# Score matmuls of an even and an odd head issued together and alternating, in a fused macaron block kernel

## Chip, cores and metric

One core of a Trainium2 chip runs the kernel. The metric is the device time of one execution in microseconds (us), the median of several.

## What is computed

A batch of 32 sequences of 256 tokens with 128 features goes through half a mixture-of-experts layer, causal attention with 16 heads of 8 features, and half a mixture-of-experts layer again. Cut to what matters:

```python
def attn(x):                       # B, T, D = 32, 256, 128; H = 16 heads, hd = 8
    Q, K, V = (split_heads(x @ W.T + b) for W, b in ((Wq, bq), (Wk, bk), (Wv, bv)))
    scores = einsum('bhid,bhjd->bhij', Q, K) / sqrt(hd)
    delta = t[:, None] - t[None, :]
    scores = where(delta < 0, -inf, scores) + where(delta < 0, 0.0, -delta)
    out = einsum('bhij,bhjd->bhid', softmax(scores), V)
    return merge_heads(out) @ Wo.T + bo

def ffn(x):                        # E = 8 experts, 2 chosen, hidden 256
    gates = softmax over the 2 largest of (x @ Wr + br)
    h = relu(einsum('btd,edh->bteh', x, W1) + b1)
    return einsum('bte,bteh,ehd->btd', gates, h, W2) + gates @ b2

x = x + 0.5 * ffn(layernorm(x))
x = x + attn(layernorm(x))
x = x + 0.5 * ffn(layernorm(x))
```

## The kernel before

The 8192 tokens are cut into 16 chunks of 512 (two sequences each, called b = 0 and 1 below). Every chunk needs 16 tiles of the first experts layer (`up`, three matmuls of 512 columns into `up_ps`, then a ReLU on ACT into `hid`), 16 of `down` (eight matmuls of 128 columns into `down_ps`, added up by DVE, L634) for the first layer and as many for the second, and between them the attention. TensorE is PE below.

A function `steps(c)` writes out the order of the work of one period of 32 slots: in slots 0 to 15 the maxima of the scores of chunk c, in slots 17 to 31 its exponentials, and beside them `up` and `down` tiles of other chunks (the first layer of a later one in slots 0 to 15, the second layer of an earlier one in slots 16 to 31; in the first and last periods there are fewer, spread over every second slot). A slot has three places, 0, 1 and 2: `up`, then half of a `down` tile, then its other half. All engines walk through the same list and each takes its own part in this order; semaphores with counted values keep them together. Periods 2 to 11 are a loop of five passes over two periods each; the rest is written out. The other steps (layer norms, router, gates, projections, `pv`, `normalise`) have fixed places in the list.

A score is computed twice. `score_max` (L938 to L960) makes the scores of one head and one b, with queries as weights, for DVE to take row maxima (L797); `score_exp` (L969 to L984) makes them once more, transposed, with the negative maxima as extra rows of the contraction, for ACT to take the exponential (L526) into `prob` and POOL to clear the part above the diagonal (L496). Both need a step for each head h and b: u = 2h + b, 32 steps of each kind per chunk, 1024 in all, and each step is a matmul of 128 columns and one of 256. `q_st` and `k_st` hold a head's split parts in 50 (`ROWS_A`) or 59 (`ROWS_B`) rows: an even head in rows 0 to 63, an odd head in rows 64 to 127.

```python
rows = slice(64 * (h % 2), 64 * (h % 2) + ROWS_A)
```

Before, `score_max` of u = 2k and 2k + 1 (one head, both b) stands at places 0 and 2 of slot k; the 32 `score_exp` steps are spread evenly over the 45 places of slots 17 to 31. The results go to the two banks of `score_ps` and, for maxima from u = 6 on, to `o_ps` as a third. A `score_max` step waits until DVE has taken what its bank held (`max_taken`), a `score_exp` step until the exponential two steps ahead of it is done (`exp_done`).

The keys and queries of the next chunk are made in slots 22 to 24: ACT writes `q_f` and `k_f`, DVE splits q into three bf16 parts, POOL splits k in four steps in slots 24 to 27 (`split_k`, L483 to L489; in the last periods slots 24 and 25). SP then writes the parts to `zq` and `zk` in DRAM and, when these have landed, reads them back into `q_st` and `k_st` in the order the scores want (L433). The first `score_max` of the next period waits for these reads (`qk_in`).

Of the kernel before, what the change touches and what calls it, by code (L numbers as in the profile page):

```python
# [11 lines left out]
P = 128  # L12
# [65 lines left out]
def steps(c):  # L78
# [6 lines left out]
    exp_at = [places[u * len(places) // (2 * H)] for u in range(2 * H)]  # L85
# [40 lines left out]
    for k in range(32):  # L126
# [39 lines left out]
def macaron_kernel(nc, x, wq, bq, wk, bk, wv, bv, wo, bo, wr, br, w1, b1, w2, b2,  # L166
# [4 lines left out]
    with ExitStack() as ctx:  # L171
# [185 lines left out]
        def max_bank(h, b):  # L357
# [82 lines left out]
        def _(pool):  # L440
# [8 lines left out]
            def body(ph):  # L449
                for s in steps(ph.c):  # L450
# [40 lines left out]
                    if s[0] == "score_exp":  # L491
                        c, h, b = s[1:]
                        pool.wait_ge(exp_done, ph.count(lambda o: 2 * H * (c + o) + 2 * h + b + 1))
                        hold(pool)
                        diag = prob[:, h % 8, b, 0:3:2, :]
                        nc.gpsimd.affine_select(out=diag, in_=diag, compare_op=ALU.is_ge, fill=0.0, base=0,  # L496
                                                pattern=[[0, 2], [1, P]], channel_multiplier=-1)\
                            .then_inc(causal_done, 1)
# [4 lines left out]
        def _(act):  # L503
            def body(ph):
                for s in steps(ph.c):
# [14 lines left out]
                    if s[0] == "score_exp":  # L520
                        c, h, b = s[1:]
                        act.wait_ge(exp_filled, ph.count(lambda o: 2 * H * (c + o) + 2 * h + b + 1))
                        if h % 4 == 0 and b == 0 and 4 * c + h // 4 >= 2:

                            act.wait_ge(pv_filled, ph.count(lambda o: 4 * (c + o) + h // 4 - 1))
                        nc.scalar.activation(prob[:, h % 8, b, :, :].rearrange("p s n -> p (s n)"),  # L526
                                             score_ps[:, b, 0:3 * P], ACT.Exp).then_inc(exp_done, 1)
# [65 lines left out]
        def _(dve):  # L593
# [3 lines left out]
            def body(ph):  # L597
                for s in steps(ph.c):
# [186 lines left out]
                    if s[0] == "score_max":  # L785
                        c, h, b = s[1:]
                        dve.wait_ge(max_filled, ph.count(lambda o: 2 * H * (c + o) + 2 * h + b + 1))
                        if c >= 1 and h == 0 and b == 0:
                            dve.wait_ge(max_step, ph.count(lambda o: MAX_STEPS * (c + o - 1) + MAX_STEPS // 2 + 1))
                        if c + h >= 1:  # L790

                            dve.wait_ge(max_taken, ph.count(lambda o: 2 * H * (c + o) + 2 * h + b - 1))
                        hold(dve)
                        for i, cols in ((0, slice(0, P)), (1, slice(P, 3 * P))):
                            width = cols.stop - cols.start

                            last = nc.vector.tensor_tensor_reduce(  # L797
                                out=score_junk[:, b, cols], in0=max_bank(h, b)[:, cols], in1=mask_sb[:, 2 * P - width:],
                                scale=1.0, scalar=-3e38, op0=ALU.add, op1=ALU.max,
                                accum_out=mx[:, 2 * b + i, h:h + 1])  # L800
# [265 lines left out]
```

## Time and profile before

| | |
|---|---|
| Median of 3 timed executions | 1709.1 us (1702.46 to 1715.77) |
| Span of the profiled execution | 1711.7 us |
| PE matmul busy | 1625.4 us (95%), 11328 instructions |
| PE weight loads busy | 1134.8 us (66%), 11328 |
| DVE busy | 1024.7 us (60%), 4571 |
| ACT busy | 736.2 us (43%), 1317 |
| POOL busy | 355.4 us (21%), 697 |
| PE's granted clock, mean over the span | 0.957 of full speed |

The profiled execution is an execution of its own, with its own time; the span runs from its first to its last instruction. Matmuls overlap in the pipeline of PE and their ends are modelled: the distance from one start to the next start tells what a matmul costs. In a name such as "score_ps<-k_st,q_st" the left side is what is written.

### The profile page before, as it was taken

What the parts mean: (1) busy time and instruction counts of PE and PEld (TensorE: products, weight loads), DVE (VectorE), ACT (ScalarE), POOL (GpSimd) and SP (SyncE); (2) the same over time, 40 slices, a digit from 0 to 9 for tenths busy, and PEclk for the clock granted to TensorE, in tenths of its full rate; (3) what the DMA queues carried; (4) which work ended last, traced back from release to release, by engine and by line L of the source; (5) the groups of instructions that cost most, each with busy time, mean ns of one, the idle gap of its engine ahead of it and who ended that gap; (6) DMA issues with size and microseconds to landing.
All of it is one profiled execution on the core that took longest, in us unless ns stands there. A gap on an engine that the chain in (4) does not pass through costs nothing. (4 is left out here: it accounts for less than half of the span.)

```text
span 1711.7 us, 35733 instructions
## 1 busy us (share of the span) xinstructions
PE 1625.4 (95%) x11328; PEld 1134.8 (66%) x11328; DVE 1024.7 (60%) x4571; ACT 736.2 (43%) x1317; POOL 355.4 (21%) x697
## 2 busy tenths in 40 slices
PE   7898999999899999999989999899999999898998
PEld 5765766767667666666656667576676766555567
DVE  5674756657376674755738567375765748372724
ACT  4333362544425344362533635336253453434343
POOL 1122040312203122040320403104031220403020
PEclk9998998999999998999989999899999999988889
DMA  3303031030300304012030210303003030303000
GB/s 108 81 2 81 2 71 19 20 69 3 82 8 20 68 3 82 8 49 41 21 70 2 58 31 21 70 2 73 16 20 69 3 81 2 75 8 75 8 2 13
DMA packets 66787, 65.74 MB, mean 38 GB/s; under 512 B 5016, under 2 KB 62112, under 8 KB 66208
## 3 DMA queue, kind: packets, MB, share of 16 engines
q1 hardware_dynamic: 66592, 63.34, 17.4%
q8 instruction: 98, 1.61, 0.4%
q14 instruction: 97, 0.79, 0.2%
HBM read 33.18 MB, written 29.36 MB: 37 GB/s over the span
## 5 line engine op out<-in xcount | busy, mean ns | idle before, releaser
L888 PE MATMUL down_ps<-w_sb,hid 128*128 128x128 f32 x4096 | 658.7, 296 | 4.6 <-ACT hid L518 4.5
L518 ACT ACTIVATE hid<-up_ps,b_sb 128x512 f32<-128x512 f32 x512 | 351.8, 687 | 656.6 <-PE up_ps L855 650.5
L888 PEld LDWEIGHTS down_ps<-w_sb,hid 128*128 128x128 f32 x4096 | 542.8, 197 | 106.8 <-issue 80.8
L496 POOL TENSOR_SCALAR_AFFINE_SELECT prob<-prob 128x256 f32<-128x256 f32 x512 | 216.1, 427 | 647.8 <-ACT prob L526 646.8
L797 DVE CUSTOM_DVE_ANT_0 score_junk<-score_ps,mask_sb 128x128 bf16<-128x128 f32 x736 | 231.2, 353 | 135.3 <-PE score_ps L958 132.3
L634 DVE SCALAR_TENSOR_TENSOR y_out<-down_ps,gates,y_out 128x128 f32<-128x128 f32 x512 | 155.4, 345 | 235.4 <-PE down_ps L888 233.3
L526 ACT ACTIVATE prob<-score_ps 128x384 f32<-128x384 f32 x512 | 247.0, 488 | 100.9 <-PE score_ps L982 90.2
L853 PE MATMUL up_ps<-xf_hi,w_hi 128*128 128x512 f32 x512 | 257.0, 502 | 22.8 <-issue 21.4
L855 PE MATMUL up_ps<-xf_hi,w_lo 128*128 128x512 f32 x512 | 207.4, 405 | 0.0
L854 PE MATMUL up_ps<-xf_lo,w_hi 128*128 128x512 f32 x512 | 207.3, 405 | 0.0
L634 DVE SCALAR_TENSOR_TENSOR x<-down_ps,gates,x 128x128 f32<-128x128 f32 x512 | 155.0, 345 | 63.9 <-PE down_ps L888 63.7
L982 PE MATMUL score_ps<-q_st,k_st 59*128 59x128 bf16 (+1 forms) x1024 | 167.3, 251 | 5.0 <-DVE mx L797 3.4
L958 PE MATMUL score_ps<-k_st,q_st 50*128 50x128 bf16 (+1 forms) x736 | 126.6, 259 | 29.2 <-DMA k_st<-zk 26.2
L853 PEld LDWEIGHTS up_ps<-xf_hi,w_hi 128*128 128x128 f32 x512 | 99.1, 194 | 72.7 <-issue 65.3
L456 POOL TENSOR_SCALAR var_eps<-mv 128x4 f32<-128x4 f32 x48 | 11.1, 232 | 651.3 <-DVE mv L657 651.3
L982 PEld LDWEIGHTS score_ps<-q_st,k_st 59*128 59x128 bf16 x1024 | 56.6, 95 | 108.1 <-issue 38.4
L958 PEld LDWEIGHTS score_ps<-k_st,q_st 50*128 50x128 bf16 x736 | 40.5, 95 | 119.8 <-issue 36.5
L855 PEld LDWEIGHTS up_ps<-xf_hi,w_lo 128*128 128x128 f32 x512 | 99.7, 195 | 24.6
L797 DVE CUSTOM_DVE_ANT_0 score_junk<-o_ps,mask_sb 128x128 bf16<-128x128 f32 (+1 forms) x288 | 90.9, 353 | 26.3 <-PE o_ps L958 22.7
L854 PEld LDWEIGHTS up_ps<-xf_lo,w_hi 128*128 128x128 f32 x512 | 101.3, 198 | 1.4
L995 PE MATMUL o_ps<-prob,v_st 128*32 128x256 f32 (+1 forms) x2048 | 101.9, 342 | 0.0
L797 DVE DVE_READ_ACCUMULATOR2_ANT mx<- 128x1 f32 x1024 | 85.2, 83 | 0.0
(101 smaller groups left out, 1341.3 us busy)
## 6 DMA issues: line engine op xcount, KB each, us to landing
q_st<-zq SPq DMA_DIRECT2D x32, 384.0 KB, 6.1
k_st<-zk SPq DMA_DIRECT2D x32, 384.0 KB, 10.0
zq<-q_part SPq DMA_DIRECT2D x16, 384.0 KB, 2.4
zk<-k_part SPq DMA_DIRECT2D x16, 384.0 KB, 2.6
x_in<-x_dram SPq DMA_DIRECT2D x16, 256.0 KB, 10.4
zq<-q_part SPq DMA_DIRECT2D x16, 256.0 KB, 2.7
zk<-k_part SPq DMA_DIRECT2D x16, 256.0 KB, 2.9
out_dram<-y_out SPq DMA_DIRECT2D x16, 256.0 KB, 2.3
```

The lines of the kernel that those rows point to most:

```text
L496: nc.gpsimd.affine_select(out=diag, in_=diag, compare_op=ALU.is_ge, fill=0.0, base=0, pattern=[[0, 2], [1, P]], channel_multiplier=-1)\
L518: nc.scalar.activation(hid[:, t % 4, :], up_ps[:, t % 2, :], ACT.Relu, bias=b1_sb[:, t:t + 1]).then_inc(up_relued, 1)
L526: nc.scalar.activation(prob[:, h % 8, b, :, :].rearrange("p s n -> p (s n)"), score_ps[:, b, 0:3 * P], ACT.Exp).then_inc(exp_done, 1)
L634: last = nc.vector.scalar_tensor_tensor(out=acc[:, k % 2, tt, :], in0=down_ps[:, half, tt % 2, :], scalar=gates[:, n % 2, tt, e:e + 1], in ...
L797: last = nc.vector.tensor_tensor_reduce(out=score_junk[:, b, cols], in0=max_bank(h, b)[:, cols], in1=mask_sb[:, 2 * P - width:], scale=1.0 ...
L853: mm(out, hi, x_hi, start=True, stop=False)
L854: mm(out, hi, x_lo, start=False, stop=False)
L855: return mm(out, lo, x_hi, start=False, stop=True)
L888: last = mm(down_ps[:, half, tt % 2, :], hid[:, (2 * e + j) % 4, tt * P:(tt + 1) * P], w2_sb[:, e, j, :], start=j == 0, stop=j == 1)
L958: last = mm(bank[:, cols], q[rows, h // 2, i0:i0 + P], k[rows, h // 2, b * T:i0 + P], start=True, stop=True)
L982: last = mm(score_ps[:, b, cols], k[rows, h // 2, j0:j0 + P], q[rows, h // 2, j0:(b + 1) * T], start=True, stop=True)
L995: last = mm(o_ps[32 * hh:32 * hh + 32, b * T + j * P:(b + 1) * T], v_st[c % 2][:, 2 * b + j, h, :], p, start=j == 0, stop=j == 1)
```

## The change

`score_max` and `score_exp` become steps of two: pair p takes the heads 2(p // 2) and 2(p // 2) + 1, an even and an odd one, for b = p % 2. Its four matmuls are issued as 128 columns of the even head, 128 of the odd one, 256 of the even one, 256 of the odd one. `score_max` of pair k stands at place 0 of slot k and place 2 is free; the 16 `score_exp` pairs are spread evenly over the 45 places. ACT, DVE and POOL handle the two halves of a pair one after the other. Before `score_max`, PE waits until all of the pair before last is taken and, from pair 3 on, the first of the last pair; before `score_exp` until both exponentials of the last pair are done. The core of the diff:

```diff
-    exp_at = [places[u * len(places) // (2 * H)] for u in range(2 * H)]
+    exp_at = [places[v * len(places) // H] for v in range(H)]
...
-            if there(c) and k < H and place != 1:
-                out.append(("score_max", c, k, place // 2))
+            if there(c) and k < H and place == 0:
+                out.append(("score_max", c, k))
             if there(c) and (k, place) in exp_at:
-                u = exp_at.index((k, place))
-                out.append(("score_exp", c, u // 2, u % 2))
-
-                if u % 8 == 4 and u > 8:
-                    out.append(("pv", c, u // 8 - 1))
-                if u % 8 == 5 and u > 8:
-                    out.append(("take_pv", c, u // 8 - 1))
+                v = exp_at.index((k, place))
+                out.append(("score_exp", c, v))
+
+                if v % 4 == 2 and v > 4:
+                    out.append(("pv", c, v // 4 - 1))
+                if v % 4 == 3 and v > 4:
+                    out.append(("take_pv", c, v // 4 - 1))
...
+        def pair(p):
+
+            return [(2 * p + i, 2 * (p // 2) + i, p % 2) for i in range(2)]
...
@@ ACT @@
-                        c, h, b = s[1:]
-                        act.wait_ge(exp_filled, ph.count(lambda o: 2 * H * (c + o) + 2 * h + b + 1))
...
-                                             score_ps[:, b, 0:3 * P], ACT.Exp).then_inc(exp_done, 1)
+                        for u, h, b in pair(v):
+                            act.wait_ge(exp_filled, ph.count(lambda o: 2 * H * (c + o) + u + 1))
+                            nc.scalar.activation(prob[:, h % 8, b, :, :].rearrange("p s n -> p (s n)"),
+                                                 score_ps[:, u % 2, 0:3 * P], ACT.Exp).then_inc(exp_done, 1)
...
@@ PE, score_max @@
-                            u = 2 * h + b
-                            pe.wait_ge(max_taken, ph.count(lambda o: 2 * H * (c + o) + u - (1 if u < 6 else 2)))
-                        bank = max_bank(h, b)
-                        rows = slice(64 * (h % 2), 64 * (h % 2) + ROWS_A)
+                            pe.wait_ge(max_taken, ph.count(lambda o: 2 * H * (c + o) + 2 * p - (0 if p < 3 else 1)))
+                            if p == 3 and c >= 1:
                                 pe.wait_ge(o_copied, ph.count(lambda o: 4 * (c + o)))
                         q, k = q_st[c % 2], k_st[c % 2]
                         for i, cols in ((0, slice(0, P)), (1, slice(P, 3 * P))):
-                            i0 = b * T + i * P
-                            last = mm(bank[:, cols], q[rows, h // 2, i0:i0 + P],
-                                      k[rows, h // 2, b * T:i0 + P], start=True, stop=True)
-                        last.then_inc(max_filled, 1)
+                            for u, h, b in pair(p):
+                                rows = slice(64 * (h % 2), 64 * (h % 2) + ROWS_A)
+                                i0 = b * T + i * P
+                                last = mm(max_bank(u)[:, cols], q[rows, h // 2, i0:i0 + P],
+                                          k[rows, h // 2, b * T:i0 + P], start=True, stop=True)
+                                if i == 1:
+                                    last.then_inc(max_filled, 1)
...
@@ PE, score_exp @@
-                            pe.wait_ge(exp_done, ph.count(lambda o: 2 * H * (c + o) + 2 * h + b - 1))
+                            pe.wait_ge(exp_done, ph.count(lambda o: 2 * H * (c + o) + 2 * v))
...
                         for j, cols in ((1, slice(2 * P, 3 * P)), (0, slice(0, 2 * P))):
-                            j0 = b * T + j * P
-                            last = mm(score_ps[:, b, cols], k[rows, h // 2, j0:j0 + P],
-                                      q[rows, h // 2, j0:(b + 1) * T], start=True, stop=True)
-                        last.then_inc(exp_filled, 1)
+                            for u, h, b in pair(v):
+                                rows = slice(64 * (h % 2), 64 * (h % 2) + ROWS_B)
+                                j0 = b * T + j * P
+                                last = mm(score_ps[:, u % 2, cols], k[rows, h // 2, j0:j0 + P],
+                                          q[rows, h // 2, j0:(b + 1) * T], start=True, stop=True)
+                                if j == 0:
+                                    last.then_inc(exp_filled, 1)
```

Two places on PE show what moves. The first is a slot of the first half of a looped period, with the maxima of an odd-numbered chunk (`k_st1`). Before:

```order
L855 MATMUL up_ps<-xf_hi,w1_lo 128x512
L958 MATMUL o_ps<-k_st1,q_st1 128x128
L958 MATMUL o_ps<-k_st1,q_st1 128x256
L888 MATMUL down_ps<-w2_sb,hid 128x128 x4
L958 MATMUL score_ps<-k_st1,q_st1 128x128
L958 MATMUL score_ps<-k_st1,q_st1 128x256
L1003 MATMUL shared_ps<-id_f,o_t 128x128 x4
```

and after (line numbers are those of the changed kernel: L860 to L862 are up, L962 score_max, L895 down, L1009 normalise):

```order
L862 MATMUL up_ps<-xf_hi,w1_lo 128x512
L962 MATMUL o_ps<-k_st1,q_st1 128x128
L962 MATMUL score_ps<-k_st1,q_st1 128x128
L962 MATMUL o_ps<-k_st1,q_st1 128x256
L962 MATMUL score_ps<-k_st1,q_st1 128x256
L895 MATMUL down_ps<-w2_sb,hid 128x128 x4
L1009 MATMUL shared_ps<-id_f,o_t 128x128 x4
```

The second score step has moved ahead of the down matmuls, into the first, and the two alternate.

The second place is in the second half, where `score_exp` stands between up and down. Before:

```order
L855 MATMUL up_ps<-xf_hi,w1_lo 128x512
L982 MATMUL score_ps<-q_st1,k_st1 128x128
L982 MATMUL score_ps<-q_st1,k_st1 128x256
L888 MATMUL down_ps<-w2_sb,hid 128x128 x4
L982 MATMUL score_ps<-q_st1,k_st1 128x128
L982 MATMUL score_ps<-q_st1,k_st1 128x256
L853 MATMUL up_ps<-xf_hi,w1_hi 128x512
```

and after (L987 is score_exp, L1001 pv):

```order
L895 MATMUL down_ps<-w2_sb,hid 128x128 x2
L987 MATMUL score_ps<-q_st1,k_st1 128x128 x2
L987 MATMUL score_ps<-q_st1,k_st1 128x256 x2
L1001 MATMUL o_ps<-prob,v_st1 32x256 x4
```

There is one group of four where there were two of two.

## Rows read from the trace of the kernel before

**Rows 1.** The page, sections 1 and 2: busy times, then tenths in 40 slices

```profile
PE 1625.4 (95%) x11328; PEld 1134.8 (66%) x11328; DVE 1024.7 (60%) x4571; ACT 736.2 (43%) x1317; POOL 355.4 (21%) x697
...
PE   7898999999899999999989999899999999898998
```

**Rows 2.** Waits of PE: us in total, times, longest us

```profile
PE score_ps L958 <- DMA k_st<-zk: 26.2, 11, 6.3
PE up_ps L853 <- issue: 21.4, 4, 6.2
PE shared_ps L897 <- DVE xn L669: 13.4, 5, 8.0
...
PE score_ps L982 <- DVE mx L797: 3.4, 4, 1.5
...
PE score_ps L958 <- DVE mx L797: 2.6, 4, 0.9
...
PE o_ps L958 <- DVE mx L797: 0.4, 2, 0.2
```

**Rows 3.** Timeline of PE, 1000 to 1003 us: start us, us, engine, instruction

```profile
1000.40 1.16 PE L888 MATMUL down_ps<-w_sb,hid 128*128 128x128 f32 x8
1001.49 0.34 PE L958 MATMUL score_ps<-k_st,q_st 50*128 50x128 bf16 x2
1001.75 0.50 PE L853 MATMUL up_ps<-xf_hi,w_hi 128*128 128x512 f32 x1
1002.09 0.39 PE L854 MATMUL up_ps<-xf_lo,w_hi 128*128 128x512 f32 x1
1002.32 0.40 PE L855 MATMUL up_ps<-xf_hi,w_lo 128*128 128x512 f32 x1
1002.65 0.34 PE L958 MATMUL o_ps<-k_st,q_st 50*128 50x128 bf16 x2
```

**Rows 4.** The chain that ended last, in order of time: start us, us

```profile
1692.69 0.89 PE down_ps L888 x8
```

**Rows 5.** Timeline of PE, then of its weight loads, at 1476 us

```profile
1476.35 0.34 PE L982 MATMUL score_ps<-q_st,k_st 59*128 59x128 bf16 x4
1476.62 1.16 PE L888 MATMUL down_ps<-w_sb,hid 128*128 128x128 f32 x8
...
1476.35 0.12 PEld L982 LDWEIGHTS score_ps<-q_st,k_st 59*128 59x128 bf16 x4 [0.20 <-issue]
```

**Rows 6.** Timeline of PE at 1524 us

```profile
1524.65 0.34 PE L958 MATMUL score_ps<-k_st,q_st 50*128 50x128 bf16 x2
1524.76 0.34 PE L958 MATMUL o_ps<-k_st,q_st 50*128 50x128 bf16 x2
1525.03 0.71 PE L888 MATMUL down_ps<-w_sb,hid 128*128 128x128 f32 x4
```

**Rows 7.** A border: timelines of POOL, SP and PE; the page's DMA issues

```profile
1183.02 1.16 POOL L489 TENSOR_TENSOR k_part<-k_rest,k_part 128x512 bf16<-128x512 f32 x1
...
1188.19 0.84 SPq L433 DMA_DIRECT2D q_st<-zq  x2
1189.09 0.98 SPq L433 DMA_DIRECT2D k_st<-zk  x2
...
1200.68 0.34 PE L958 MATMUL score_ps<-k_st,q_st 50*128 50x128 bf16 x2 [0.84 <-DMA k_st<-zk]
...
k_st<-zk SPq DMA_DIRECT2D x32, 384.0 KB, 10.0
```

**Rows 8.** Timeline of PE at a border where the loop jumps back

```profile
1097.45 0.79 PE L853 MATMUL up_ps<-xf_hi,w_hi 128*128 128x512 f32 x1 [5.68 <-issue]
...
1099.03 0.50 PE L958 MATMUL score_ps<-k_st,q_st 50*128 50x128 bf16 x2
```

**Rows 9.** Windows: slots 7 to 12; first half; second half of a period

```profile
core 0: us, PE busy (x) PEld busy (x) DVE busy (x) ACT busy (x) POOL busy (x), PEclk, DMA share, GB/s
1218.82:1236.94 18.12, 18.12 (x119) 12.82 (x120) 15.35 (x84) 5.69 (x9) 1.27 (x2) 1.00 0.01 2
...
1200.70:1246.10 45.40, 45.40 (x311) 31.53 (x312) 34.08 (x185) 13.25 (x20) 1.27 (x2) 1.00 0.03 7
1248.80:1296.80 48.00, 48.00 (x367) 33.40 (x367) 26.03 (x88) 30.41 (x58) 19.85 (x39) 1.00 0.24 58
```

**Rows 10.** Timeline of DVE at 1232 us

```profile
1232.08 0.60 DVE L634 SCALAR_TENSOR_TENSOR x<-down_ps,gates,x 128x128 f32<-128x128 f32 x2
1232.60 0.28 DVE L797 CUSTOM_DVE_ANT_0 score_junk<-o_ps,mask_sb 128x128 bf16<-128x128 f32 x1
...
1233.15 0.08 DVE L797 DVE_READ_ACCUMULATOR2_ANT mx<- 128x1 f32 x1
```

**Rows 11.** Timeline of ACT at 1258 us

```profile
1258.67 0.69 ACT L518 ACTIVATE hid<-up_ps,b_sb 128x512 f32<-128x512 f32 x1 [0.41 <-PE up_ps L855]
1259.26 0.48 ACT L526 ACTIVATE prob<-score_ps 128x384 f32<-128x384 f32 x1
```

**Rows 12.** Windows behind two borders; the granted clock stands after POOL

```profile
990.80:998.80 8.00, 8.00 (x51) 5.58 (x55) 3.70 (x20) 0.69 (x1) 0.00 (x0) 0.59 0.01 3
...
1200.70:1208.70 8.00, 8.00 (x74) 5.41 (x74) 4.33 (x25) 1.86 (x3) 0.00 (x0) 1.00 0.12 34
```

More of the change, by code:

```diff
@@ L355, in ln_count, with max_bank @@
             return ph.count(lambda o: per * (k + o if which == 0 else call(which, k + o)))
-        def max_bank(h, b):
-            u = 2 * h + b
+        def max_bank(u):
             n = u % 2 if u < 6 else (u - 7) % 3
             return o_ps if n == 2 else score_ps[:, n, :]
+        def pair(p):
+            return [(2 * p + i, 2 * (p // 2) + i, p % 2) for i in range(2)]
         @block.sync
@@ L491, in body @@
                     if s[0] == "score_exp":
-                        c, h, b = s[1:]
[L493 to L498, printed above, removed]
+                        c, v = s[1:]
+                        for u, h, b in pair(v):
+                            pool.wait_ge(exp_done, ph.count(lambda o: 2 * H * (c + o) + u + 1))
+                            hold(pool)
+                            diag = prob[:, h % 8, b, 0:3:2, :]
+                            nc.gpsimd.affine_select(out=diag, in_=diag, compare_op=ALU.is_ge, fill=0.0, base=0,
+                                                    pattern=[[0, 2], [1, P]], channel_multiplier=-1)\
+                                .then_inc(causal_done, 1)
             phases(pool, body)
@@ L785, in body @@
                     if s[0] == "score_max":
[L786 to L800, printed above, removed]
-                        last.then_inc(max_taken, 1)
+                        c, p = s[1:]
+                        for u, h, b in pair(p):
+                            dve.wait_ge(max_filled, ph.count(lambda o: 2 * H * (c + o) + u + 1))
+                            if c >= 1 and u == 0:
+                                dve.wait_ge(max_step, ph.count(lambda o: MAX_STEPS * (c + o - 1) + MAX_STEPS // 2 + 1))
+                            if c >= 1 or u >= 2:
+                                dve.wait_ge(max_taken, ph.count(lambda o: 2 * H * (c + o) + u - 1))
+                            hold(dve)
+                            for i, cols in ((0, slice(0, P)), (1, slice(P, 3 * P))):
+                                width = cols.stop - cols.start
+                                last = nc.vector.tensor_tensor_reduce(
+                                    out=score_junk[:, u % 2, cols], in0=max_bank(u)[:, cols],
+                                    in1=mask_sb[:, 2 * P - width:],
+                                    scale=1.0, scalar=-3e38, op0=ALU.add, op1=ALU.max,
+                                    accum_out=mx[:, 2 * b + i, h:h + 1])
+                            last.then_inc(max_taken, 1)
                     if s[0] == "split_max":
@@ L969, in body @@
                     if s[0] == "score_exp":
[L970 to L978 removed]
+                        c, v = s[1:]
+                        if v % (H // 2) == 0:
+                            pe.wait_ge(max_in[v // (H // 2)], ph.count(lambda o: 96 * (c + o + 1)))
+                        if v == 0:
+                            pe.wait_ge(max_taken, ph.count(lambda o: 2 * H * (c + o + 1)))
+                        else:
+                            pe.wait_ge(exp_done, ph.count(lambda o: 2 * H * (c + o) + 2 * v))
                         q, k = q_st[c % 2], k_st[c % 2]
                         for j, cols in ((1, slice(2 * P, 3 * P)), (0, slice(0, 2 * P))):
[L981 to L984 removed]
+                            for u, h, b in pair(v):
+                                rows = slice(64 * (h % 2), 64 * (h % 2) + ROWS_B)
[4 more added lines that the diff above has]
+                                    last.then_inc(exp_filled, 1)
                     if s[0] == "pv":
```

29 lines of the change are left out of this document (9 added, 20 removed).

## Prediction

> **What bounds the kernel now.** I read the page's first two sections first. TensorE (PE) is busy 95% of the span, DVE 60%, ACT 43%, and the row of tenths for PE has no dip below 7 [rows 1]. That alone says little, because ends of matmuls are modelled, so the list of PE's waits comes second: all PE waits in this span sum to about 82 us (26.2 us for the q/k staging DMA in 11 waits, 21.4 us at "issue", where the profile shows no releaser, in 4, 13.4 us for layer norms in 5, and small ones) [rows 2]. The other 1630 us are PE working down its own queue. So the kernel is bound by how fast PE gets through its instructions, and what counts is the distance from one matmul's start to the next one's.
>
> Third, the timeline of PE in one steady stretch [rows 3]. Here the reader is to compare starts, not durations. Eight down matmuls without interruption take 0.89 us, 0.112 each [rows 4]. With a score step ahead of them, the eight run from 1000.40 to 1001.49, which is 1.09 us. The next score step then lasts 0.26 us to the start of the up matmuls (1001.49 to 1001.75), and its neighbours last 0.27. The first up matmul behind it takes 0.34 us to the next start where the second one, of the same 512 columns, takes 0.23; the last up matmul before a score step takes 0.33. So a score step costs three things: about 0.10 us to enter (0.33 - 0.23), 0.265 us for itself, and 0.10 to 0.11 us behind it, when the next kind of matmul has begun but its second weight load is not hidden. 1.09 - 0.89 = 0.20 us is the same sum of entry and exit, read from the down matmuls. Together 0.465 us per lone step, of which only a part is the 384 columns that stream. The score matmuls use 50 or 59 rows of the array in one half; up and down use 128. Every change between the two kinds is paid for.
>
> **What two steps cost side by side.** The trace of before already holds the new case. In the stretches in which there are few up and down matmuls, two score steps sometimes stand next to each other. At 1476.35 four score matmuls (the second half-batch of head 10 and the first of head 11, an even and an odd head, in the two halves of the rows) reach the next down matmul at 1476.62: 0.27 us for four, as much as two take alone [rows 5]. At 1524.65 the two steps are both of head 15, in one half of the rows: 1524.65 to 1525.03, 0.38 us [rows 6]. So the halves do run beside each other, and the four weight loads hide too (0.12 us in all, [rows 5]).
>
> **The change on PE.** I count how often a score run (score matmuls with no other kind between) stands in the order. Before: 1024 steps in 966 runs, 908 of one step and 58 of two; 64 runs in each of the chunks 1 to 12, fewer in chunks 0 and 13 to 15. After: 512 pairs in 512 runs, since no two pairs touch. With 0.265 + 0.20 = 0.465 us for a lone step, and 0.275 + 0.20 = 0.475 for a double one:
> before 908 x 0.465 + 58 x 0.475 = 449.8 us; after 512 x 0.475 = 243.2 us; difference 206.6 us. For the few same-half doubles I take the low price, which leaves the sum a little too small. The same number of instructions is issued on each engine; no DMA is added.
> Against this, some steps that stood beside a score run and shared its entry now stand behind down matmuls and pay one of their own: the last pv of a chunk (slot 2) and one bias_down (slot 18), 32 x 0.10 = 3 us.
>
> **What then comes late.** PE is faster by some 14 us in each period (32 x 0.455), and each wait that was covered by it has to be asked for again.
>
> Border of a period. The last of the four splits of k on POOL starts at 1183.02 and takes 1.16 us; then the writes to zk and the reads back into q_st and k_st (issued 1188.19 to 1190.07), which land 10.0 us (median) after issue; PE arrives at the first score step and waits 0.84 us, to 1200.68 [rows 7]. That chain of some 17 us does not shrink. It is started from slot 27, and between there and the border lie five pairs, so PE arrives 5 x 0.455 = 2.3 us earlier and waits this much longer. There are 10 borders at which PE already waits after the first (the waits of [rows 2] but one); in two of them some runs were double before. 22 us. The four borders at which the loop jumps back (4 to 6 us at "issue" each, [rows 2]) have no DMA wait: at 1097.45 PE resumes after 5.68 us and finds the data there [rows 8], so there the idle time at "issue" covers the chain, and I count nothing.
>
> DVE in the first half of a period. Over 18.12 us of slots 7 to 12, DVE is busy 15.35 us [rows 9]. PE's share of it falls by 6 x 0.455 to 15.4 us: DVE is just full there. Over the whole first half it is busy 34.1 us of 45.4, soon of some 38. PE can run ahead: pair p needs only the first maximum of pair p-1. From [rows 10] one step's two reductions last 0.64 us, a pair's 1.28 us and an addition 0.61 us, together 1.9 us in a slot of about 2.56 us. I take 0.6 us lost in each of the 13 full periods, 8 us, and 2 us in each of the last two, in which PE waits for DVE already (2.6, 3.4 and 0.4 us in [rows 2]), 4 us more. Bounds: nothing, if the slack of one slot swallows it, and 3 us a period (the whole excess if DVE needs a tenth more than its busy time because of hand-overs), 45 us.
>
> The exponentials. A pair now waits for both exponentials of the pair before it, since both banks are taken. From pair to second exponential: 0.27 us for the pair, perhaps a ReLU of 0.69 us in ACT's queue, 2 x 0.48 us, and hand-overs [rows 11]: up to 2.0 us. PE needs some 2.5 us from pair to pair ((48.0 - 16 x 0.455) / 16, [rows 9]), but from the first to the second pair of a period, between which only eight down matmuls stand (0.27 + 0.20 + 0.89), 1.4 us. One such wait of 0.4 us per period: 6 us. Bounds 0 and 20 us (a second place of that kind and some lag).
>
> The clock. PE's granted clock is 0.957 over the span; behind a border wait the eight us from 990.80 were granted 0.59 and the same stretch from 1200.70, after a wait of the same size, 1.00 [rows 12]. That is TensorE falling from 2.4 to 1.2 GHz after idling, sometimes. With border waits of 3 us in place of 0.8 I expect three borders more to fall. In [rows 12] a fall costs 0.41 x 8 = 3.3 us, so with a little for longer ones 8 us. Bounds 0 and 25 us (all ten borders).
>
> **The sum.** 206.6 - 3 - 22 - 12 - 6 - 8 = 155.6 us. The profiled execution spans 1711.7 us, 2.6 above the median of the three timed ones (1709.1), whose own spread is 13 us. 1711.7 - 155.6 = 1556.1, less some of those 2.6: I forecast 1555 us.
>
> **The rivals.**
> (a) Little is given back. The sum with the low bounds of DVE, ACT and clock is 206.6 - 3 - 22 = 182 us: 1528 us. For it: PE idles nowhere in the middle of a period now, and DVE has a slot of slack. Against it: DVE at 15.35 in 15.4 us.
> (b) DVE becomes the bound in the first halves. With the high bounds (45 for DVE, 20 for ACT, 25 for the clock): 206.6 - 3 - 22 - 90 = 92 us, 1618 us; the middle of this case is near 1595. For it: the busy share in slots 7 to 12, and that DVE takes its work in order, so that one late semaphore delays both banks. Against it: in the second half of a period DVE is busy only 26.0 of 48.0 us [rows 9]. The Trainium skill (TensorEngine Tiling, Performance Considerations, PSUM Bottleneck) has this as a rule: array packing speeds up TensorE but not the emptying of PSUM, which may then become the bottleneck; by that rule this case would be the likeliest. The trace has DVE at 60% and ACT at 43% over the whole, which leaves room the rule does not count.
> (c) The halves don't overlap when alternating. Then a pair costs as in [rows 6], 0.38 + 0.20 = 0.58 us: 449.8 - 512 x 0.58 = 153 us, less 3 and three quarters of the 48: 114 us, 1597 us. For it: the program order of the trace's double steps is head by head, not alternating, so exactly this order is not shown. Against it: [rows 5] shows two 128-column and two 256-column matmuls in the time of one each, which alternation can only make easier.
> (d) Slower: the round trip through the two banks. If every one of the 256 pairs of exponentials had to wait for its predecessor's banks, the gain would be gone at 155.6 / 256 = 0.6 us of wait per pair, that is from a round trip of 2.5 + 0.6 = 3.1 us on; at 3.2 us (256 x 0.7 = 179 us lost) the kernel would take 1733 us. For it: the pair waits for a later event than a lone step did, and ACT serves ReLUs in between. Against it: 2.0 us is the longest trip that the rows give.
> (e) The change doing nothing on PE has no support: the order shows 512 runs in place of 966.
>
> **How the numbers follow.** The forecast case 0.52, (a) 0.20, (b) 0.20, (c) 0.05, (d) 0.03. The range: down to 1525 with (a), up to 1605 with (c) and the larger part of (b); it leaves out the worst of (b) and (d). A change of under about 1% (17 us) could not be told from none with this kernel. Faster by over 1%: all but (d) and an unnamed rest, 0.95; within 1%: 0.03; slower: 0.02.
>
> **What would show it.** Score runs of four matmuls lasting 0.27 to 0.28 us to the next kind; entry and exit still 0.10 each; slots of the first half 2.55 us long where they were 3.0; PE's wait for k_st at 23 + 26 = some 48 us in place of 26.2; small new waits of score_max for DVE in slots 7 to 12 and of the second pair of exponentials for ACT; DVE's busy sum unchanged near 1025 us and its share near 66%. The prediction is wrong if a pair lasts 0.38 us or more, if PE's waits for DVE or ACT exceed 50 us together, or if entry and exit grow.

## The result and the profile after

| | before | after |
|---|---|---|
| Median | 1705.78 us (4 runs, 1701.31 to 1715.77) | 1529.25 us (4 runs, 1527.85 to 1530.13) |
| Profiled execution, span | 1711.7 us | 1527.9 us |
| PE's granted clock | 0.957 | 0.961 |

The ratio on record is 0.8923, with a 95% interval of 0.8879 to 0.8968: 10.8% less time. The two medians of the table alone give 0.8965; 46 further executions of the kernel before, run beside the experiments, have a median of 1711.2 us, and 1529.25 is 0.8937 of that. The forecast of 1555 us was 0.910 of 1709.1. The measured ratio times 1709.1 is 1525 us, the very edge of the range. The direction held, and so did the mechanism on PE; the losses that were set against it did not come as forecast, and the gain was larger.

The page of the kernel after, sections 1 and 2, answers to [rows 1]:

```profile
PE 1423.8 (93%) x11328; PEld 1067.4 (70%) x11328; DVE 1004.2 (66%) x4571; ACT 719.3 (47%) x1317; POOL 351.2 (23%) x697
...
PE   7988899999989998999989999899999999787888
```

The instruction counts are the same, and PE is still the busiest engine. DVE's share is the 66% that was forecast, but not by the sum behind it: its busy time fell from 1024.7 to 1004.2 us, where about 1025 was forecast, and the span is shorter than forecast too.

The timeline of PE answers to [rows 3] and [rows 5] (start us, us, engine, line, instruction; L860 to L862 are up, L962 score_max, L895 down in this kernel):

```profile
551.85 0.40 PE L862 MATMUL up_ps<-xf_hi,w_lo 128*128 128x512 f32 x1
552.17 0.23 PE L962 MATMUL o_ps<-k_st,q_st 50*128 50x128 bf16 x1
552.18 0.23 PE L962 MATMUL score_ps<-k_st,q_st 50*128 50x128 bf16 x1
552.24 0.27 PE L962 MATMUL o_ps<-k_st,q_st 50*128 50x256 bf16 x1
552.24 0.27 PE L962 MATMUL score_ps<-k_st,q_st 50*128 50x256 bf16 x1
552.44 0.71 PE L895 MATMUL down_ps<-w_sb,hid 128*128 128x128 f32 x4
```

The two matmuls of 128 columns start together, the two of 256 columns 0.07 us later, and the next kind 0.27 us after the first. The last up matmul lies 0.32 us ahead of the run, where 0.23 is the distance to the next kind without a switch: the entry still costs some 0.10 us.

The waits of PE answer to [rows 2] (us in total, times, longest us):

```profile
PE score_ps L962 <- DMA k_st<-zk: 34.9, 11, 7.8
PE up_ps L860 <- issue: 21.2, 4, 5.5
PE shared_ps L904 <- DVE xn L674: 14.5, 5, 8.1
...
PE o_ps L962 <- DVE mx L803: 5.1, 17, 1.4
...
PE score_ps L987 <- ACT prob L531: 3.7, 17, 0.6
PE score_ps L962 <- DVE mx L803: 3.7, 5, 1.4
```

With the others they sum to 98.5 us; before it was 81.6 us. From this the difference of the two profiled spans can be split in three. Waits: +16.9 us. Time lost to the clock, as (1 - granted clock) x span: 0.043 x 1711.7 = 73.6 us before, 0.039 x 1527.9 = 59.6 us after, so -14.0 us. The rest, PE's own queue at full clock, is -183.8 - 16.9 + 14.0 = -186.7 us. The clock's term is an estimate, and it is that of one pair of executions: by the same formula the 46 executions of the kernel before lost 69.9 us on average (granted 0.951 to 0.969), the four of the kernel after 60.8, a difference of 9 us.

| | forecast | measured |
|---|---|---|
| PE's queue | -206.6 + 3 = -203.6 | -186.7 |
| waits | 22 + 12 + 6 = +40 | +16.9 |
| clock | +8 | -14.0 |
| sum | -155.6 | -183.8 |

### The profile page after: what moved, and what is told of

It is laid out like the page before. It is cut to its first block and busy times, and to the rows that moved or that the text cites. A ratio compares the mean times of both kernels' runs of the same rounds, so it can differ in the third digit from the quotient of the medians.

```text
span 1527.9 us, 35718 instructions
## 1 busy us (share of the span) xinstructions
PE 1423.8 (93%) x11328; PEld 1067.4 (70%) x11328; DVE 1004.2 (66%) x4571; ACT 719.3 (47%) x1317; POOL 351.2 (23%) x697
## 5 line engine op out<-in xcount | busy, mean ns | idle before, releaser
L895 PE MATMUL down_ps<-w_sb,hid 128*128 128x128 f32 x4096 | 635.5, 293 | 4.8 <-ACT hid L522 4.4
L895 PEld LDWEIGHTS down_ps<-w_sb,hid 128*128 128x128 f32 x4096 | 543.4, 197 | 93.4 <-issue 59.0
L500 POOL TENSOR_SCALAR_AFFINE_SELECT prob<-prob 128x256 f32<-128x256 f32 x512 | 207.1, 423 | 531.9 <-ACT prob L531 531.5
L803 DVE CUSTOM_DVE_ANT_0 score_junk<-score_ps,mask_sb 128x128 bf16<-128x128 f32 x736 | 224.9, 354 | 126.6 <-PE score_ps L962 118.2
L860 PE MATMUL up_ps<-xf_hi,w_hi 128*128 128x512 f32 x512 | 253.1, 494 | 21.9 <-issue 21.2
L531 ACT ACTIVATE prob<-score_ps 128x384 f32<-128x384 f32 x512 | 222.3, 488 | 56.5 <-PE score_ps L987 53.2
L862 PE MATMUL up_ps<-xf_hi,w_lo 128*128 128x512 f32 x512 | 206.8, 404 | 0.0
L639 DVE SCALAR_TENSOR_TENSOR x<-down_ps,gates,x 128x128 f32<-128x128 f32 x512 | 154.7, 344 | 26.2 <-PE down_ps L895 26.2
L860 PEld LDWEIGHTS up_ps<-xf_hi,w_hi 128*128 128x128 f32 x512 | 100.4, 196 | 47.1 <-issue 40.3
L962 PE MATMUL score_ps<-k_st,q_st 50*128 50x128 bf16 (+1 forms) x736 | 90.3, 261 | 38.8 <-DMA k_st<-zk 34.9
L862 PEld LDWEIGHTS up_ps<-xf_hi,w_lo 128*128 128x128 f32 x512 | 99.9, 195 | 24.0
L962 PEld LDWEIGHTS score_ps<-k_st,q_st 50*128 50x128 bf16 x736 | 29.1, 95 | 101.8 <-issue 37.6
L1001 PE MATMUL o_ps<-prob,v_st 128*32 128x256 f32 (+1 forms) x2048 | 96.5, 329 | 0.0
L987 PE MATMUL score_ps<-q_st,k_st 59*128 59x128 bf16 (+1 forms) x1024 | 88.0, 251 | 4.4 <-ACT prob L531 3.7
L1001 PEld LDWEIGHTS o_ps<-prob,v_st 128*32 128x32 f32 x2048 | 57.4, 110 | 31.6 <-issue 7.0
```

What stands on the lines that cost most here:

```text
L639: last = nc.vector.scalar_tensor_tensor(out=acc[:, k % 2, tt, :], in0=down_ps[:, half, tt % 2, :], scalar=gates[:, n % 2, tt, e:e + 1], in ...
L803: last = nc.vector.tensor_tensor_reduce(out=score_junk[:, u % 2, cols], in0=max_bank(u)[:, cols], in1=mask_sb[:, 2 * P - width:], scale=1. ...
L860: mm(out, hi, x_hi, start=True, stop=False)
L862: return mm(out, lo, x_hi, start=False, stop=True)
L895: last = mm(down_ps[:, half, tt % 2, :], hid[:, (2 * e + j) % 4, tt * P:(tt + 1) * P], w2_sb[:, e, j, :], start=j == 0, stop=j == 1)
L962: last = mm(max_bank(u)[:, cols], q[rows, h // 2, i0:i0 + P], k[rows, h // 2, b * T:i0 + P], start=True, stop=True)
```

## The experiments

All are edits of the changed kernel. Their ratios are to the kernel of before, run beside them on the same chip.

**The halves and the order inside a run.** The first makes a pair of the two b of one head, so that both lie in one half of the rows:

```diff
-            return [(2 * p + i, 2 * (p // 2) + i, p % 2) for i in range(2)]
+            return [(2 * p + i, p, i) for i in range(2)]
```

> A pair is now the two b of one head, in one half of the rows; everything else as in the changed kernel. Theory (the two halves of the rows overlap): the four score matmuls take 0.375 us to the next kind, as in rows 6, in place of 0.268: 512 x 0.107 = 55 us more on PE, of which some 8 us come back from shorter waits, so 1570 to 1585 us. Rival (only the merging of two steps into one run matters): run length 0.27 us and 1529 us.

Measured 1582.57 us, ratio 0.9248 (0.922 to 0.9275). The run is longer still than expected, here at full clock:

```profile
1000.87 0.50 PE L962 MATMUL score_ps<-k_st,q_st 50*128 50x128 bf16 x4
1001.30 1.16 PE L895 MATMUL down_ps<-w_sb,hid 128*128 128x128 f32 x8
```

0.43 us, not 0.375. The two steps of [rows 6] ran one after the other; issued in turn in one half the four matmuls take 0.05 us more. The overlap of the halves is worth 512 x (0.43 - 0.27) = 82 us of queue and 53 us of the time: PE's waits were shorter here, 76.1 us in all and not 98.5. Merging alone, in one half, still gives 7.5% over before.

The second keeps the two halves but issues one head after the other:

```diff
-                        for i, cols in ((0, slice(0, P)), (1, slice(P, 3 * P))):
-                            for u, h, b in pair(p):
+                        for u, h, b in pair(p):
+                            for i, cols in ((0, slice(0, P)), (1, slice(P, 3 * P))):
...
-                        for j, cols in ((1, slice(2 * P, 3 * P)), (0, slice(0, 2 * P))):
-                            for u, h, b in pair(v):
+                        for u, h, b in pair(v):
+                            for j, cols in ((1, slice(2 * P, 3 * P)), (0, slice(0, 2 * P))):
```

> Even and odd head in one run, but not alternating: 128 and 256 columns of the even head, then 128 and 256 of the odd one. Theory (PE starts the odd head's matmuls beside the even head's by itself, as in rows 5): run of 0.273 us, at most 3 us more, 1529 to 1533 us. Rival (alternation is what makes them overlap): run of 0.33 to 0.375 us, 1560 to 1585 us.

Measured 1525.4 us, 4 us under the expected range, but with a ratio of 0.8914 (0.8888 to 0.8941) not to be told from the changed kernel. The run is the same although the odd head's 128 columns are issued after the even head's 256 (`o_ps` and `score_ps` are the two banks of the pair):

```profile
1001.41 0.23 PE L962 MATMUL o_ps<-k_st,q_st 50*128 50x128 bf16 x1 [0.22 <-DVE mx L803]
1001.41 0.23 PE L962 MATMUL score_ps<-k_st,q_st 50*128 50x128 bf16 x1
1001.47 0.27 PE L962 MATMUL o_ps<-k_st,q_st 50*128 50x256 bf16 x1
1001.48 0.27 PE L962 MATMUL score_ps<-k_st,q_st 50*128 50x256 bf16 x1
1001.68 1.16 PE L895 MATMUL down_ps<-w_sb,hid 128*128 128x128 f32 x8
```

So alternation is not what makes the halves overlap; standing next to each other is. The Trainium skill (TensorE: Matmul & The Clock Gate, What overlaps and what doesn't) says that matmuls start and end strictly in program order. This trace differs: a matmul that is third in the program is recorded at 1001.41, ahead of the second at 1001.47.

**Which part of the kernel the gain comes from.** In three variants `score_exp`, `score_max` or both are lone steps again, at the places of before, in the new order of heads. The core for the exponentials (the other engines' part and `score_max` likewise):

```diff
-    exp_at = [places[v * len(places) // H] for v in range(H)]
+    exp_at = [places[u * len(places) // (2 * H)] for u in range(2 * H)]
...
-                            for u, h, b in pair(v):
+                            for u, h, b in pair(w // 2)[w % 2:w % 2 + 1]:
```

> Only the maxima are paired; the exponentials are lone steps spread over 32 of 45 places as before (in the new order of heads). Theory (a run's price is the same anywhere, 0.465 us for a lone step): some 230 runs more x 0.456 = 105 us, less 10 us of waits: 1615 to 1635 us. Rival (the pairs of exponentials gave little, since they wait for both banks): under 1580 us.

> Only the exponentials are paired; the maxima are lone steps at places 0 and 2. Theory: some 235 runs more x 0.456 = 107 us, less 10 us of waits: 1615 to 1640 us. Rival (DVE bounds the first halves, so the pairs of maxima gave little): under 1590 us.

> The heads in the new order (even and odd in turn), but every step alone and at the places of before: 966 runs again. Theory (only the number of runs and the overlap inside a run count): the time of before, 1700 to 1716 us, waits as in rows 2. Rival (the order of heads has a share in the gain): under 1690 us.

Measured: exponentials alone lone 1609.76 us, ratio 0.9405 (0.9377 to 0.9432); maxima lone 1620.98 us, 0.9462 (0.9428 to 0.9496); both 1708.07 us, 0.9959 (0.9927 to 0.999). With both lone the kernel is back within half a per cent of before, so the new order of heads has a share of 0.7% at most (the lower end of the interval). Each kind gives about half of the gain, 81 and 92 us. The first is 5 us under its expected range. DVE in the first halves and the two banks in the second take little away: PE's waits for maxima sum to 6.3 us with the maxima lone and 8.8 with both kinds paired, its waits for exponentials to 1.4 us with the exponentials lone and 3.7 with both paired.

**What a switch is.** Here the score matmuls use all 128 rows. They then add up two heads, and the exponential is scaled down; the output is not the reference's.

```diff
-                                rows = slice(64 * (h % 2), 64 * (h % 2) + ROWS_A)
+                                rows = slice(0, P)
...
-                                rows = slice(64 * (h % 2), 64 * (h % 2) + ROWS_B)
+                                rows = slice(0, P)
...
-                                                 score_ps[:, u % 2, 0:3 * P], ACT.Exp).then_inc(exp_done, 1)
+                                                 score_ps[:, u % 2, 0:3 * P], ACT.Exp, scale=1e-3).then_inc(exp_done, 1)
```

> Score matmuls take all 128 rows of q_st and k_st, so they sum over two heads (the output is not attention's), and the exponential is scaled down to stay finite; order, counts, columns and types are those of the changed kernel. Theory (the 0.10 us on each side of a score run is the change between using half of the rows and all of them): entry and exit vanish, the four matmuls no longer overlap and take 0.33 us: 512 x (0.33 - 0.468) = -70 us, 1460 to 1475 us. Rival (the price belongs to the change between bf16 and f32): 0.33 + 0.20 us a run, +31 us, 1550 to 1565 us.

Measured 1490.52 us, ratio 0.8711 (0.8669 to 0.8752): faster than the changed kernel although nothing overlaps any more. The timeline of PE:

```profile
500.05 0.50 PE L962 MATMUL score_ps<-k_st,q_st 128*128 128x128 bf16 x4 [1.57 <-DMA k_st<-zk]
500.39 1.06 PE L895 MATMUL down_ps<-w_sb,hid 128*128 128x128 f32 x8
501.20 0.48 PE L860 MATMUL up_ps<-xf_hi,w_hi 128*128 128x512 f32 x1
501.52 0.40 PE L861 MATMUL up_ps<-xf_lo,w_hi 128*128 128x512 f32 x1
501.76 0.39 PE L862 MATMUL up_ps<-xf_hi,w_lo 128*128 128x512 f32 x1
501.99 0.50 PE L962 MATMUL score_ps<-k_st,q_st 128*128 128x128 bf16 x4
```

The run takes 0.34 us and is entered 0.23 us after the last up matmul (501.76 to 501.99), as if it were another up matmul; the eight down matmuls behind it take 0.81 us to the next kind's first start, not 1.09. Types and order are unchanged, so the 0.10 us on each side belongs to the change between 50 or 59 rows in one half and all 128 rows. Whether it is the half or the smaller number of rows that counts, the experiment does not separate. The total, 39 us less, is short of the 54 to 69 us expected. The waits rose again, from 98.5 to 123.0 us in all (PE for `k_st` 37.5 us, for DVE's maxima 12.6 and 6.6 us), and a run beside `pv`, which uses a quarter of the array's columns, is still switched. The Trainium skill (TensorEngine Tiling, Tiling Modes, Key Properties) says that changing the tiling mode drains TensorE. This trace agrees that such a change costs time, 0.10 us to enter and 0.10 to leave; that it is a drain, no run here shows.

**The waits at the borders.** The four splits of k stand in slots 24 and 25 in all periods:

```diff
-        beside += [(("split_k", m, n), 24 + (n if c < LOOP_TO else n // 2), 0) for n in range(4)]
+        beside += [(("split_k", m, n), 24 + n // 2, 0) for n in range(4)]
```

> The four splits of k on POOL stand in slots 24 and 25 in all periods, not one in each of slots 24 to 27. Theory (the border wait is that chain's, anchored at its last split): the chain starts up to 5 us earlier in 12 periods, the waits for k_st at the eight borders before the last two that now have them (0.9 to 2.0 us each, 10.7 us in all) go, some falls of PE's clock with them: 1510 to 1520 us. Rival (q's half of the chain or SP's queue is as late, so the wait stays): k_st waits within 3 us of 34.9 us and 1526 to 1530 us.

Measured 1492.9 us (1486.65 to 1495.74), ratio 0.8725 (0.8694 to 0.8756): 36 us under the changed kernel where 9 to 19 were expected. The waits of PE say why:

```profile
PE score_ps L962 <- DMA k_st<-zk: 20.2, 4, 7.2
...
PE up_ps L860 <- issue: 3.6, 2, 1.8
PE up_ps L860 <- DVE x L756: 3.0, 2, 1.5
```

The waits for `k_st` fall by 14.7 us, but those at the loop's four jumps fall as well, from 21.2 to 6.6 us (at two of them the profile now names DVE where it named "issue"), and the clock rises to 0.977 (0.023 x 1484.9 = 34.2 us lost, 25 us less; on average over the six executions 42.8, 18 less). Most of the 5 us at a jump was not the jump's own. At one of them, in the changed kernel, the DMA view of 960 to 976 us (40 slices of 0.4 us; packets of three queues):

```profile
DMA  9999999999999999999999999930000000300000
...
q1 hardware_dynamic: 2029, 1.73, 75.7%
q8 instruction: 2, 0.03, 0.9%
q14 instruction: 4, 0.03, 0.8%
```

and PE's timeline there:

```profile
966.63 1.15 PE L929 MATMUL shared_ps<-b_sb,gates_t 8*128 8x128 f32 x8
973.16 0.79 PE L860 MATMUL up_ps<-xf_hi,w_hi 128*128 128x512 f32 x1 [5.38 <-issue]
```

The DMA engines are full with the reads of q, k and x until 970.7 us. Of the six instruction packets of this stretch three start at 970.4 to 970.5 us, as the reads run out (the other three at 973.7), and PE resumes at 973.16, 2.8 us after the first. With the splits early the reads at the same jump end at 938.1 us, the first instruction packet starts at 938.6, just as PE's last matmuls ahead of the jump begin, and PE resumes 2.9 us later, at 941.55. In the changed kernel that packet comes 3.7 us after the last matmuls begin (966.63). So the fetch of instructions stands behind the reads. To test that, the splits stand early in odd periods alone, which end at the jumps (and before periods 2 and 12), and then in even ones alone. This is the first edit; the second has `c % 2 == 1`:

```diff
-        beside += [(("split_k", m, n), 24 + (n if c < LOOP_TO else n // 2), 0) for n in range(4)]
+        beside += [(("split_k", m, n), 24 + (n if c < LOOP_TO and c % 2 == 0 else n // 2), 0) for n in range(4)]
```

> The splits of k stand early (slots 24 and 25) only in odd periods, whose chain ends at the borders at which the loop jumps back (and at those before periods 2 and 12). Theory (PE's 5 us at "issue" there are the fetch of the loop's first instructions, which stands in the DMA engines behind the reads of q and k): the issue waits fall from 21.2 us to under 8, k_st waits only by 3 us, with fewer stretches at 1.2 GHz 1503 to 1514 us. Rival (the jump costs what it costs): issue waits of 20 to 22 us, 1523 to 1529 us.

> The splits stand early only in even periods, whose chain ends at the other borders. Theory: k_st waits fall by 10 us (2.0, 1.2, 1.6, 1.6, 1.4 and some 3 us of 5.8), issue waits stay at 21 us; with the clock 1508 to 1518 us, and the gains of this run and of e9_early_jump add up to that of e5_split_early. Rival (the gain of e5_split_early was all at the jumps): 1524 us or more.

Measured 1503.24 us, ratio 0.8809 (0.8769 to 0.8848), with this in PE's waits:

```profile
PE score_ps L962 <- DMA k_st<-zk: 29.8, 9, 8.0
...
PE up_ps L860 <- issue: 7.5, 4, 2.0
```

and 1504.45 us, 4 us under the expected range, ratio 0.8816 (0.8775 to 0.8856), with this:

```profile
PE score_ps L962 <- DMA k_st<-zk: 22.3, 6, 7.6
PE up_ps L860 <- issue: 20.0, 4, 5.4
```

Each moves mostly its own wait: the first takes 13.7 us from the jumps and 5.1 from `k_st`, the second 12.6 from `k_st` and 1.2 from the jumps. The medians' gains (26 and 25 us) sum to more than the 36 us of both together; in the profiled executions it is 24 and 23 against 43, and by the ratios 1.1 and 1.1 points against 2.0. Part of each gain is clock, and runs of one kernel differ by up to 10 us here, so how far they add is not settled.

**More of the same, for speed.** With all splits early, the whole chain of q and k stands two, then four slots earlier in periods 13 and 14. This is the second edit; the first has 2 in place of 4 and moves `seed_x2` as well:

```diff
-        beside += [(("ln_stats", 0, m), 18, 2), (("ln_apply", 0, m), 19, 2), (("seed_x2", m), 20, 0),
+        d = 4 * (c > LOOP_TO)
+        beside += [(("ln_stats", 0, m), 18 - d, 2), (("ln_apply", 0, m), 19 - d, 2), (("seed_x2", m), 20, 0),
...
-        beside += [(("split_k", m, n), 24 + (n if c < LOOP_TO else n // 2), 0) for n in range(4)]
+        beside += [(("split_k", m, n), 24 - d + n // 2, 0) for n in range(4)]
```

> As e5_split_early, and in periods 13 and 14 the whole chain of q and k (layer norm, projections, splits) stands two slots earlier. Theory (the 7.2 and 7.8 us at the last two borders are the same chain): these fall by 4 us each, 1500 to 1512 us. Rival (DVE and the shared bank are full there, so that the wait moves to another step): within 2 us of e5_split_early.

> As e8_chain_early, with the chain of q and k four slots earlier in periods 13 and 14. Theory: the last waits for k_st there (3.9 us each) go: 1477 to 1484 us. Rival (DVE is full in those slots and other waits take their place): 1485 us or more.

Measured 1485.95 us, ratio 0.8685 (0.865 to 0.872), and 1480.58 us, ratio 0.8686 (0.8641 to 0.8731). The first is 14 us under its expected range, which was built on the forecast of the early splits and lay wholly above what these reached (1492.9 us); the second is inside. The waits for `k_st` fall from 20.2 to 11.8 and 6.7 us, but the last step is given back elsewhere: PE's waits for layer norms (`xn`) rise from 12.5 to 18.5 us between the two, and all waits together are 68.1 and 66.7 us. The two cannot be told apart. Both beat the changed kernel by 3% and the one before by 13%.

**The price beside other steps.** The second `send_max` of a period moves behind a run of exponentials:

```diff
-                   (("split_max", c, 1), 17, 0), (("send_max", c, 1), 19, 1)]
+                   (("split_max", c, 1), 17, 0), (("send_max", c, 1), 19, 2)]
```

> The changed kernel with the second send_max of a period at place 2 of slot 19, right behind a pair of exponentials, not between two halves of a down tile. Theory (a step of another kind beside a score run shares its switch, which my price of 0.20 us for every run left out): 16 x 0.20 = 3 us less on PE, 1522 to 1528 us. Rival (no sharing): 1528 to 1531 us.

Measured 1525.46 us, but over runs from 1517.0 to 1528.66, ratio 0.8883 (0.8843 to 0.8922): the interval overlaps that of the changed kernel, so the time decides nothing. The timeline shows the sharing:

```profile
1017.63 0.34 PE L987 MATMUL score_ps<-q_st,k_st 59*128 59x128 bf16 x4
1017.90 0.39 PE L971 MATMUL shared_ps<-id_b,mx_part 128*24 128x128 bf16 x4
1018.23 0.50 PE L860 MATMUL up_ps<-xf_hi,w_hi 128*128 128x512 f32 x1
```

The four transposes of `send_max` take 0.33 us behind a run (1017.90 to 1018.23), and 0.32 us behind down matmuls in the changed kernel (below): they pay the same exit wherever they stand. Behind down matmuls they pay an entry too: the eight down matmuls ahead of them in the changed kernel take 1.09 us, of which 0.89 is their own, 0.10 the exit of the run ahead and 0.10 this entry. Behind a run they pay none, since the run lasts the same 0.27 us there.

## Why the prediction was right, and where it was wrong

The gain was 28 us larger than the sum said (183.8 against 155.6), and the table splits that: 22 us come from the clock, 23 from the waits, and 17 go the other way, on PE's queue. So the steps that failed in the direction of the miss are those under "What then comes late": the clock, forecast to lose 8 us, gave 14 back in the profiled pair; the border cost 8.7 us and not 22; DVE and ACT cost about 5 and not 18. The price of the change on PE was taken too high at the same time. That the time still came out at the edge of the range is luck in part, since the errors have opposite signs.

**Bound, and what a run costs: right.** PE's start-to-start distances were the thing to read. 512 runs are in the profile after, 0.27 us each at full clock; the overlap read from [rows 5] and the lack of it in [rows 6] were confirmed by the first experiment, and the switch of 0.10 us on each side by the one with full rows.

**PE's queue: 203.6 us forecast, 186.7 measured.** What failed here is the 0.20 us for every run and the "32 x 0.10 = 3 us" against it. The price was read between up and down matmuls. The timeline of before has this where `send_max` stands behind a lone step:

```profile
1230.42 1.16 PE L888 MATMUL down_ps<-w_sb,hid 128*128 128x128 f32 x8
1231.52 0.34 PE L958 MATMUL o_ps<-k_st,q_st 50*128 50x128 bf16 x2
1231.78 0.39 PE L966 MATMUL shared_ps<-id_b,mx_part 128*24 128x128 bf16 x4
1232.11 0.50 PE L853 MATMUL up_ps<-xf_hi,w_hi 128*128 128x512 f32 x1
```

and that of after, with the step gone, this:

```profile
1090.81 1.16 PE L895 MATMUL down_ps<-w_sb,hid 128*128 128x128 f32 x8
1091.90 0.39 PE L971 MATMUL shared_ps<-id_b,mx_part 128*24 128x128 bf16 x4
1092.22 0.50 PE L860 MATMUL up_ps<-xf_hi,w_hi 128*128 128x512 f32 x1
```

From the down matmuls to up it is 1.69 us before and 1.41 us after: the lone step's removal gave 0.28 us, not 0.465, because the switch stays. With 32 such steps, 16 of `pv` and 16 of `bias_down`, that is 64 x 0.2 = 12.8 us in place of my 3, 10 of the missing 17 us. Another 4 lie at the transposes: the four of `normalise` take 0.42 us behind a lone step (1004.27 to 1004.69 before) and 0.36 behind down matmuls (1076.80 to 1077.16 after), so the exit there costs 0.06 us and not 0.10, and some 90 steps (60 of `normalise`, 30 of two other transposes) lost a score step ahead of them. The two variants with lone steps agree in sign: 224 and 230 more runs cost 81 and 92 us in all, 0.36 and 0.40 us each and not 0.456, partly since PE's other waits were 12 and 6 us shorter there. The last 3 us I cannot assign.

**The border: 22 us forecast, 8.7 measured** (26.2 to 34.9). This step failed. The sum took the five pairs between slot 27 and the border and left the start of the chain where it was. But POOL's last split moved too. From the write of `k_f` to the end of the splits, POOL works in order behind the exponentials' diagonals. Before, the first split starts at 1172.39 and the last ends at 1184.18 ([rows 7] has the last):

```profile
1172.39 0.68 POOL L483 CAST k_part<-k_f 128x512 bf16<-128x512 f32 x1 [0.56 <-ACT k_f L577]
```

That is 11.8 us. After:

```profile
1039.18 0.61 POOL L486 CAST k_part<-k_f 128x512 bf16<-128x512 f32 x1 [0.68 <-ACT k_f L582]
...
1046.03 1.16 POOL L492 TENSOR_TENSOR k_part<-k_rest,k_part 128x512 bf16<-128x512 f32 x1
```

8.0 us. PE arrives at the border 15.7 us after the last split ends before (1184.18 to 1199.84) and 15.2 us after it now (1047.19 to 1062.42): 0.5 us of cover lost, not 2.3. The wait there went from 0.84 to 1.41 us. (These are borders inside the loop, one in each kernel.)

**The jumps: no loss forecast, and 21.4 against 21.2 us measured**, but for a wrong reason. I took the 5 us at "issue" as the jump's own time that covers the chain. The experiment with odd periods shows that most of it is the chain's: it shrinks to 1.9 us each when the reads are done earlier. That the number agreed was luck.

**DVE and ACT: 18 us forecast, about 5 measured.** PE's waits for maxima are 8.8 us (5.1 + 3.7) where they were 6.4, those for exponentials 3.7 where they were 1.2, in 17 waits of at most 0.6 us: about one per period, as forecast, but of 0.2 us in the looped periods and not 0.4. Slots 7 to 12, and then a whole first half, in the kernel after (busy us of PE, PEld, DVE, ACT, POOL, then clock, DMA share, GB/s):

```profile
1082.16:1097.02 14.86, 14.71 (x113) 11.01 (x112) 13.79 (x79) 5.31 (x8) 1.27 (x2) 1.00 0.01 3
...
1063.80:1102.70 38.90, 38.72 (x298) 28.92 (x298) 31.79 (x177) 12.57 (x19) 1.27 (x2) 0.96 0.03 9
```

In slots 7 to 12 DVE is busy 13.79 of 14.86 us, 93%, so it was nearly full as forecast, but PE waited 0.15 us there and not the 0.6 that I took. The step that failed is the 0.6 us a period: a nearly full DVE cost PE next to nothing. That PE can run ahead, with the third bank, is the likely reason, and was not tested by itself. Over the whole half DVE is busy 31.79 of 38.90 us, 82%, and PE 38.72. So rival (b) did not happen. The Trainium skill (TensorEngine Tiling, Performance Considerations, PSUM Bottleneck) says that emptying PSUM may become the bottleneck; in this trace it came close and did not.

**The clock: 8 us lost forecast, 14 us won measured.** This step failed. It counted falls, and the number of falls was not the point: the trace has 17 stretches at 1.2 GHz before and 18 after, but 148 us of them before and 120 after. Behind a jump, before and then after:

```profile
1094.00:1104.00 10.00, 6.54 (x23) 4.20 (x24) 1.98 (x11) 1.25 (x2) 0.00 (x0) 0.54 0.08 17
```

```profile
970.00:980.00 10.00, 6.84 (x38) 4.79 (x42) 2.88 (x17) 1.37 (x2) 0.00 (x0) 0.66 0.07 17
```

The stretch at 1.2 GHz behind about the same idle time was shorter (granted 0.66, not 0.54, over ten us). At the four jumps these stretches sum to 48 us before and 27 after, which at half clock is 10 of the 14 us. Why, no run here tests. Some of it is chance between executions: over all of them the difference was 9 us. Rival (a), with little given back, came nearest: 1528 us. It had the clock and the waits for DVE and ACT at nothing; its number was met because the shorter gain on PE's queue and the clock's gain cancel.

## What to carry to other kernels

Where matmuls that use part of the rows stand between matmuls that use all of them, count the groups, not the matmuls: each group pays 0.2 us of switching here, against 0.27 us for its four matmuls. Put steps of the two halves of the rows side by side; alternating them adds nothing. When the main engine gets faster, look for what a chain of transfers starts from before costing the wait at its end, since the start moves too; and idle time at a loop's jump is worth a look at the DMA engines at that moment.

## What was not expected of the hardware

- The fetch of a loop's first instructions goes through the same DMA engines as data (six instruction packets around a jump). With them full of reads PE stood 5 us at "issue" at each jump, 1.9 us when the reads were done before (21.2 against 7.5 us in four jumps).
- Four matmuls in one half of the rows take 0.43 us when issued 128, 128, 256, 256 columns, and 0.38 us as 128, 256, 128, 256 [rows 6].
- Matmuls in different halves of the rows are recorded out of program order (the third at 1001.41 us, the second at 1001.47).
- All-row matmuls without overlap (0.34 us a run) beat overlapped half-row ones with their switches (0.27 + 0.20 us).
